# Attention's x and k turned by DMA, and a third pair of PSUM banks in the second FFN, in a three-stage layer on eight cores

## The chip, the cores and the metric

One Trainium2 chip, 8 cores, one program on all of them. Each core takes one batch row (2048 tokens of 1024 numbers) and all weights; the cores exchange nothing. The time is the device time in microseconds of the slowest core. Engines: TensorE (PE), VectorE (DVE), ScalarE (ACT), GpSimd (POOL), and SP, which only issues DMAs here.

## The reference

```python
x = L0_attn_x                                     # 8 x 2048 x 1024, float32
x = x + 0.5 * ffn(layernorm(x), w_gate, w_up, w_down)
x = x + attention(layernorm(x), Wq, Wk, Wv, Wo, Wg1, Wg2, gamma, beta)
x = x + 0.5 * ffn(layernorm(x), w_gate, w_up, w_down)

# ffn: fp4_linear quantises x and w in blocks of 16 to 4-bit values times a scale
h = silu(fp4_linear(x, w_gate)) * fp4_linear(x, w_up)       # 1024 -> 2816
return fp4_linear(h, w_down)                                # 2816 -> 1024

# attention: 16 heads of 64, no softmax
q, k = rope(silu(x @ Wq)), rope(silu(x @ Wk)); v = x @ Wv
energy = tril(q @ k.T)
out = (energy @ v) * sigmoid(x @ Wg1 @ Wg2)
return (layernorm(out) * gamma + beta) @ Wo
```

## The kernel before

The program is written engine by engine: each engine has one list of instructions in a fixed order, written out by hand, and waits on semaphores (`t.wait_ge(*at(name, key))` waits until the instruction that was given that name by `done` or `landed` has finished). Nothing is reordered, so an instruction that waits holds all that stand behind it on its engine. SP is such an engine as well: its DMAs are issued in the order of `sync_program`, and a wait on SP holds every later DMA. Tokens go in 16 tiles of 128 (NT = 16).

The stages follow one another: quantising and turning the weights beside gate and up of the first FFN (to about 470 us in the profile), the first down projection (to 678), attention (to about 1067), the second FFN (to the end).

The first down projection, `down_tensor` (L591 on): for each tile, 22 blocks of h in `hqT0[i % 2]` against Wd, in two halves of 512 columns, 44 matmuls into one of two PSUM accumulators: tile i uses `(psd, psd2)[i % 2]`, so tile 15 uses psd2. VectorE adds the result to x (`add_x`, `x_added0`, L1372), and SP stores the new x to HBM (`s_x1`, L433). `psd2` lies in the same two banks (0 and 1) as attention's `psP`; `psd` lies in banks 4 and 5. During the last three tiles, attention's first three tiles of x are loaded (`xl`, L449), their statistics taken, and the first two normalised (`attention_normalise`, L1105, writes `xb[c % 2]`, `x_normed`).

Attention works in 8 groups of two chunks; a chunk is one tile. The projections of a group need its normalised x turned: feature blocks on the partitions, in `xnT[g % 2]`. The state update of a chunk (`state`, L809: the running sum of k times v) needs the roped k turned back, in `ktm`. Both turns are done by TensorE: `x_turn` (L703) and `k_turn` (L742) call `turn8` (L687), eight 128x128 transposes against the identity into the one bank `psY`, which ScalarE then copies out (`x_out`, `k_out`, through `bank_out`, L1119, 1024 columns); the normalised output of each chunk goes through the same bank (`y_turn`, copied out by `y_out`). `y_order` lists the uses of `psY` in order, and each use waits until the copy of the one before has ended.

A prologue does group 0: on TensorE x_turn(0), x_turn(1), the eight q and k projections of group 0 with a rotation (the rope's permutation, into the one bank `psR`) after each, values(0,0), values(0,1), k_turn(0,0), k_turn(0,1), gate1(0), x_turn(2), x_turn(3). Beside it VectorE takes statistics(3) and statistics(4) and ScalarE does normalise(2), (3) and (4) between its silus and copies. Then, for chunk c of group g, TensorE's list is (q in the even chunk, k in the odd one):

```python
scores(c, 0)
project(n, g + 1, 0); project(n, g + 1, 1); rotate(n, g + 1, 0)
intra(c, 0); y_turn(c - 1); scores(c, 1)
project(n, g + 1, 2); rotate(n, g + 1, 1)
intra(c, 1); state(c)
gate2(c); project(n, g + 1, 3); rotate(n, g + 1, 2)
x_turn(c + 4)              # while g + 2 < 8
out_proj(c - 1); rotate(n, g + 1, 3)
# after the odd chunk:
values(g + 1, 0); k_turn(g + 1, 0); values(g + 1, 1); k_turn(g + 1, 1); gate1(g + 1)
```

VectorE's list for a chunk is mask, rope, mask, rope, add_state, statistics(c + 5), gate_o with its own statistics, rope, add_out(c - 1), rope. `psP` has two banks, used in turn (`next_P` waits until the use two back has been read). On SP, `attention_traffic` (L504) loads x tiles six ahead (`xl`) as soon as the tile three back has been normalised, the tiles to be added to (`xr`), stores the results to `s_x2`, copies Wd to HBM during the first four chunks and loads the second FFN's weights.

The second FFN has its weights resident. `gate_up1` (L632) is one unit: tile i, column chunk c (five of 512 and one of 256 columns), n = 6i + c, eight matmuls for gate into `psg1[n % 2]` and eight for up into `psu1[n % 2]`; from n = 2 on it waits for `h_made1` of unit n - 2, VectorE's product of silu(gate) and up (`make_h`). SP turns the quantised x and h by DMA here already: `turn_x1` (L459, eight blocks of 128x128) and `turn_h1` (L466, twelve blocks for part A, ten for part B), with `dma_start_transpose`. TensorE's order: units 0 and 1 (before the last chunk's output projection), 2 to 5, then for every tile units of the next tile, `down` of the tile, and so on; the down projection of tile 0 stands behind unit 9. `psT1` is a bank that only the very first x tile uses (`x_turn1(0)`).

Of the kernel before, what the change touches and what calls it, by code (L numbers as in the profile page):

```python
# [19 lines left out]
FFI = 2816  # L20
# [121 lines left out]
def build_program():  # L142
# [65 lines left out]
    hqT0 = [A(f"hqT0_{i}", FFI, BF16) for i in range(2)]  # L208
# [48 lines left out]
    ktm = [A(f"ktm{j}", DM, BF16) for j in range(2)]  # L257
# [87 lines left out]
    psT1 = [PS(f"psT1_{i}", 1024, BF16) for i in (1, 0)][::-1]  # L345
# [157 lines left out]

    def attention_traffic(y):  # L504
# [86 lines left out]
    def down_tensor(t):  # L591
# [6 lines left out]
        for i in range(NT):  # L598
# [6 lines left out]
            ps = (psd, psd2)[i % 2]  # L605
# [19 lines left out]
    def x_turn1(t, i):  # L625
        t.wait_ge(*at("x_quantised", 1, i))
        for s in range(8):
            m = t.transpose(psT1[0][:, s * 128:(s + 1) * 128],
# [3 lines left out]
    def gate_up1(t, i, c):  # L632
# [51 lines left out]
    def attention_tensor(t):  # L684
# [18 lines left out]
        def x_turn(c):  # L703
            t.wait_ge(*at("x_normed", c))
            turn8(lambda s: xb[c % 2][:, s * 128:(s + 1) * 128], 0)

        def project(n, g, u):
# [3 lines left out]
            if u == 0 and n == "q":  # L711
                t.wait_ge(*at("axT_ready", 2 * g + 1))
# [28 lines left out]

        def k_turn(g, j):  # L742
            t.wait_ge(*at("qk_rope", (g * 2 + 1) * 4 + 3))
            kf = qkf["k"][g % 2]
            turn8(lambda s: kf[:, s * GTOK + j * 128:s * GTOK + (j + 1) * 128], 0)
# [63 lines left out]
        def state(c):  # L809
            g, j = c // 2, c % 2  # L810
            t.wait_ge(*at("ktm_ready", c))
            t.wait_ge(*at("masked", c, 1, 1))
            for m_ in range(8):
                m = t.matmul(psC[m_ // 4][:, (m_ % 4) * 128:(m_ % 4 + 1) * 128],
                             ktm[j][:, m_ * 128:(m_ + 1) * 128],
# [28 lines left out]
        x_turn(0)  # L844
        x_turn(1)
        t.wait_ge(*at("x_added0", NT - 1))
# [8 lines left out]
        k_turn(0, 0)  # L855
        k_turn(0, 1)
        gate1(0)
        x_turn(2)
        x_turn(3)
        for g in range(NG):  # L860
            more = g + 1 < NG
            for j in range(2):
# [25 lines left out]
                if g + 2 < NG:  # L888
                    x_turn(c + 4)
# [41 lines left out]
    def y_order():  # L931

        out = [("x", 0), ("x", 1), ("k", 0), ("k", 1), ("x", 2), ("x", 3)]
        for g in range(NG):
            for c in (2 * g, 2 * g + 1):
                if c >= 1:
                    out += [("y", c - 1)]
                if g + 2 < NG:
                    out += [("x", c + 4)]
            if g + 1 < NG:  # L940
                out += [("k", 2 * g + 2), ("k", 2 * g + 3)]
        return out + [("y", NT - 1)]
# [123 lines left out]
    def x_out1(s, i):  # L1066
        s.wait_ge(*at("turned1", i))
        done(s.copy(z["xqT"][i][:], psT1[0][:]), "xT_ready1", i)

    def ffn_scalar(s, f):  # L1070
# [8 lines left out]
        def silu(i, c):  # L1079
# [5 lines left out]
            done(s.activation(z["sg"][n % 2][:, 0:mw], psg1[n % 2][:, 0:mw], AF.Silu),  # L1085
# [27 lines left out]
    def attention_scalar(s):  # L1113
        def normalise(c):
            attention_normalise(s, c)

        def bank_out(dst, u, name=None, *key):
            s.wait_ge(*at("y_bank", u))
            done(s.copy(dst, psY[:].rearrange("p (k q) -> p k q", q=128)), "y_bank_free", u)  # L1119
            if name:  # L1120
                S.same(("y_bank_free", u), (name,) + key)

        def x_out(c):
            g, j = c // 2, c % 2
            if g >= 2:
                s.wait_ge(*at("P", PUSE[("g1", g - 2, 0)]))
            dst = xnT[g % 2][:].rearrange("p (k q) -> p k q", q=GTOK)[:, :, j * 128:(j + 1) * 128]
            bank_out(dst, YUSE[("x", c)], "axT_ready", c)

        def k_out(c):  # L1130
            if c >= 2:
                s.wait_ge(*at("state_mm", c - 2))
            bank_out(ktm[c % 2][:].rearrange("p (k q) -> p k q", q=128), YUSE[("k", c)],
                     "ktm_ready", c)
# [61 lines left out]
        x_out(0)  # L1196
        x_out(1)
# [9 lines left out]
        k_out(0)  # L1207
        k_out(1)
        g1_out(0)
        normalise(3)  # L1210
        x_out(2)
        x_out(3)
        normalise(4)
        for g in range(NG):
            more = g + 1 < NG
            for j in range(2):
# [14 lines left out]
                if g + 2 < NG:  # L1231
                    x_out(c + 4)
# [8 lines left out]
            if more:  # L1241
                v_out(2 * g + 2)
                k_out(2 * g + 2)
                v_out(2 * g + 3)
                k_out(2 * g + 3)
# [4 lines left out]
    def block_inverse(v, tag, src, nb, bm, sh, iv, *key):  # L1250

        done(v.tensor_reduce(bm[:, 0:nb], wb(src), AX.X, ALU.max, apply_absolute_value=True),  # L1252
             tag + "_max", *key)
        v.wait_ge(*at(tag + "_max", *key))
        done(v.tensor_scalar(sh[:, 0:nb], bm[:, 0:nb], HSC, HMIN, ALU.mult, ALU.max),
             tag + "_sh", *key)
        v.wait_ge(*at(tag + "_sh", *key))
# [23 lines left out]
    def up_vector(v):  # L1281
        def statistics(i):
# [4 lines left out]
            done(v.bn_stats(st6[:, 6:12], xin0[i % 4][:, 512:1024]), "x_stats0", i)  # L1287
            v.wait_ge(*at("x_stats0", i))
# [78 lines left out]
    def down_vector(v):  # L1367
        def add_x(i):
# [3 lines left out]
            done(v.scalar_tensor_tensor(x[:], (psd, psd2)[i % 2][:], 0.5, x[:],  # L1372
# [15 lines left out]
    def statistics1(v, i):  # L1388
# [5 lines left out]
        done(v.bn_stats(z["st6"][:, 6:12], x[:, 512:1024]), "x_stats1", i)  # L1394
# [370 lines left out]
```

## Time and profile before

| what | us |
|---|---|
| median of 3 runs | 1545.1 |
| lowest and highest run | 1540.7, 1552.4 |
| the profiled execution | 1543.0 |
| its span on its slowest core (core 1) | 1541.5 |
| spans of the eight cores | 1525.8 to 1541.5 |
| TensorE busy | 1335.9 (87%) |
| VectorE busy | 1118.4 (73%) |
| ScalarE busy | 738.3 (48%) |
| GpSimd busy | 347.6 (23%) |

All rows of the trace are of one execution on core 1, whose times count from the start of its span. In a timeline a row is: start, duration, engine (SPq is SP's queue of DMAs, PEld TensorE's weight loads), line, operation, out<-in, shapes, count, and in brackets how long the engine had been idle before it and what ended that. Matmuls overlap, so a row of many ends a little after the next one starts. The granted clock (PEclk) is 1.00 at 2.4 GHz and 0.50 at 1.2 GHz.

### The profile page before, as it was taken

What the parts mean: (1) busy time and instruction counts of PE and PEld (TensorE: products, weight loads), DVE (VectorE), ACT (ScalarE), POOL (GpSimd) and SP (SyncE); (2) the same over time, 40 slices, a digit from 0 to 9 for tenths busy, and PEclk for the clock granted to TensorE, in tenths of its full rate; (3) what the DMA queues carried; (4) which work ended last, traced back from release to release, by engine and by line L of the source; (5) the groups of instructions that cost most, each with busy time, mean ns of one, the idle gap of its engine ahead of it and who ended that gap; (6) DMA issues with size and microseconds to landing.
All of it is one profiled execution on the core that took longest, in us unless ns stands there. A gap on an engine that the chain in (4) does not pass through costs nothing.

```text
span 1541.5 us, 25511 instructions; the slowest of 8 cores (1525.8 to 1541.5 us)
## 1 busy us (share of the span) xinstructions
PE 1335.9 (87%) x8328; PEld 723.4 (47%) x8328; DVE 1118.4 (73%) x1518; ACT 738.3 (48%) x934; POOL 347.6 (23%) x365
## 2 busy tenths in 40 slices
PE   0465889999896999897999999967999999999995
PEld 0232334555553544455665666633444444444442
DVE  7985886888756999925667776645778778778772
ACT  5684555888743655524555555533233232233320
POOL 5541222665522232301122221110000000000000
PEclk9978999999997999998999999989999999999998
DMA  6459897687852589714232231174331421322211
GB/s 198 144 172 198 174 166 226 181 255 248 260 187 84 200 270 314 263 69 144 93 121 105 112 127 56 56 250 156 89 74 54 98 62 53 98 62 61 77 49 46
DMA packets 115489, 217.89 MB, mean 141 GB/s; under 512 B 68064, under 2 KB 70368, under 8 KB 110368
## 3 DMA queue, kind: packets, MB, share of 16 engines
q1 hardware_dynamic: 114816, 207.62, 42.5%
q0 software_dynamic: 544, 8.65, 4.7%
q8 instruction: 69, 1.13, 0.3%
q14 instruction: 60, 0.49, 0.1%
HBM read 143.89 MB, written 73.92 MB: 141 GB/s over the span
## 4 chain that ended last, share of the span: by engine, by line
PE 59%; DVE 20%; DMA 8%; issue 7%; ACT 2%; DVEq 1%; SPq 1%; POOL 0%; ACTq 0%; POOLq 0%
PE psd L666 10%; PE psg L650 10%; PE psu L650 10%; PE psP L716 6%; DMA s_h<-hc 6%; PE psg L586 5%; PE psu L586 5%; PE psP L737 4%; PE psd L610 3%; DVE bmh L1252 3%; DVE hq L1270 2%; DVE wbm L1252 2%; PE psP L830 2%; PE psT L560 2%; DVE wq L1270 1%
## 5 line engine op out<-in xcount | busy, mean ns | idle before, releaser
L1609 POOL TENSOR_TENSOR wl<-wl,wiv 128x1024 f32<-128x1024 f32 (+1 forms) x68 | 175.3, 2577 | 145.5 <-DVE wiv L1258 145.5
L586 PE MATMUL psg<-Wcg,xqT 128*128 128x512 bf16 (+1 forms) x768 | 178.8, 378 | 6.5 <-DVE hc L1317 4.2
L650 PE MATMUL psg<-Wg,xqT 128*128 128x512 bf16 (+1 forms) x768 | 169.7, 364 | 7.0 <-DVE hB L1422 2.9
L586 PE MATMUL psu<-Wcu,xqT 128*128 128x512 bf16 (+1 forms) x768 | 172.6, 369 | 0.0
L650 PE MATMUL psu<-Wu,xqT 128*128 128x512 bf16 (+1 forms) x768 | 169.3, 364 | 0.0
L666 PE MATMUL psd<-Wd,hqT 128*128 128x512 bf16 x704 | 156.4, 382 | 11.3 <-DMA hqT<-hqB 11.3
L610 PE MATMUL psd<-Wd,hqT 128*128 128x512 bf16 x704 | 159.5, 383 | 0.0
L1085 ACT ACTIVATE sg<-psg 128x512 f32<-128x512 f32 x96 | 53.5, 559 | 197.4 <-PE psg L650 195.9
L560 PE MATMUL psT<-ident,wq 128*128 128x128 bf16 x528 | 45.7, 236 | 95.2 <-DVE wq L1270 68.8
L650 PEld LDWEIGHTS psg<-Wg,xqT 128*128 128x128 bf16 x768 | 75.3, 98 | 85.3 <-issue 9.3
L586 PEld LDWEIGHTS psu<-Wcu,xqT 128*128 128x128 bf16 x768 | 77.0, 100 | 81.6 <-issue 6.8
L666 PEld LDWEIGHTS psd<-Wd,hqT 128*128 128x128 bf16 x704 | 69.2, 98 | 95.8 <-issue 14.0
L650 PEld LDWEIGHTS psu<-Wu,xqT 128*128 128x128 bf16 x768 | 75.6, 98 | 78.7 <-issue 3.1
L586 PEld LDWEIGHTS psg<-Wcg,xqT 128*128 128x128 bf16 x768 | 74.8, 101 | 76.7 <-issue 18.5
L1642 POOL TENSOR_SCALAR rs<-mv 128x1 f32<-128x1 f32 x32 | 6.8, 214 | 459.2 <-DVE mv L1396 377.9
L610 PEld LDWEIGHTS psd<-Wd,hqT 128*128 128x128 bf16 x704 | 68.3, 99 | 78.0 <-issue 3.6
L1317 DVE TENSOR_TENSOR hc<-sg,psu 128x512 f32<-128x512 f32 x96 | 60.6, 636 | 60.6 <-ACT sg L996 21.8
L1516 DVE TENSOR_TENSOR sTm<-psC,mask 128x512 bf16<-128x512 f32 x64 | 41.2, 686 | 67.2 <-PE psC L779 66.9
L560 PEld LDWEIGHTS psT<-ident,wq 128*128 128x128 bf16 x528 | 37.3, 105 | 111.3 <-issue 102.4
L1609 POOL TENSOR_TENSOR hin<-hin,ivh0B 128x1280 f32<-128x1280 f32 x16 | 53.4, 3340 | 159.0 <-DVE ivh0B L1258 159.0
L1270 DVE SCALAR_TENSOR_TENSOR wq<-wl,wsh 128x1024 bf16<-128x1024 bf16 (+1 forms) x68 | 82.0, 1205 | 9.2 <-ACT wl L961 9.1
L1252 DVE TENSOR_REDUCE wbm<-wl 128x64 f32<-128x1024 f32 (+1 forms) x68 | 80.3, 1181 | 10.9 <-DMA wl<-wdown 6.9
(133 smaller groups left out, 2402.7 us busy)
## 6 DMA issues: line engine op xcount, KB each, us to landing
hin<-s_h SPq DMA_DIRECT2D x16, 1408.0 KB, 9.9
s_h<-hc SPq DMA_DIRECT2D x80, 256.0 KB, 5.5
xin<-x SPq DMA_DIRECT2D x32, 512.0 KB, 8.9
wl<-wgate SPq DMA_DIRECT2D x22, 512.0 KB, 4.4
wl<-wup SPq DMA_DIRECT2D x22, 512.0 KB, 4.5
wl<-wdown SPq DMA_DIRECT2D x16, 512.0 KB, 5.1
s_x<-xin SPq DMA_DIRECT2D x16, 512.0 KB, 7.6
xl<-s_x SPq DMA_DIRECT2D x16, 512.0 KB, 7.3
```

The costliest lines, as they stand in the source:

```text
L560: m = t.transpose(psT[u % 2][:, s * 128:(s + 1) * 128], src[:, (s0 + s) * 128:(s0 + s + 1) * 128], ident[:])
L586: m = t.matmul(ps[n % 3][:, 0:mw], xqT0[i][:, kk * 128:(kk + 1) * 128], Wc[w][c % 3][:, kk * mw:(kk + 1) * mw], start=(kk == 0), stop=(kk ...
L610: m = t.matmul(ps[:, hf * 512:(hf + 1) * 512], hqT0[i % 2][:, kk * 128:(kk + 1) * 128], Wd0[:, kk * DM + hf * 512:kk * DM + (hf + 1) * 512 ...
L650: m = t.matmul(ps[n % 2][:, 0:mw], xT[:, kk * 128:(kk + 1) * 128], z["W" + w][:, DK * m0 + kk * mw:DK * m0 + (kk + 1) * mw], start=(kk == ...
L666: m = t.matmul(psd1[:, hf * 512:(hf + 1) * 512], z["hqT"][:, kk * 128:(kk + 1) * 128], z["Wd"][:, kk * DM + hf * 512:kk * DM + (hf + 1) * ...
L716: m = t.matmul(ps[:, e * 256:(e + 1) * 256], aw[n][:, kk * DM + m_ * 128:kk * DM + (m_ + 1) * 128], xnT[g % 2][:, kk * GTOK:(kk + 1) * GTO ...
L737: m = t.matmul(ps[:], xnT[g % 2][:, kk * GTOK + j * 128:kk * GTOK + (j + 1) * 128], aw["v"][:, kk * DM + hf * 512:kk * DM + (hf + 1) * 512 ...
L1085: done(s.activation(z["sg"][n % 2][:, 0:mw], psg1[n % 2][:, 0:mw], AF.Silu), f"silu{f}", n)
L1252: done(v.tensor_reduce(bm[:, 0:nb], wb(src), AX.X, ALU.max, apply_absolute_value=True), tag + "_max", *key)
L1270: done(v.scalar_tensor_tensor(wb(dst), low[:, :, :, 0], P_64, over16(sh, nb), ALU.mult, ALU.mult), tag + "_quantised", *key)
L1317: done(v.tensor_tensor(hc[n % 4][:, 0:mw], sg0[n % 2][:, 0:mw], psu0[n % 3][:, 0:mw], ALU.mult), "h_made0", n)
L1609: done(g.tensor_tensor(wb(x), wb(x), over16(iv, nb), ALU.mult), scaled or name + "_scaled", *key)
```

## The change

SP turns attention's x and k by DMA, as the second FFN does its own. `turn_x(c)` turns a normalised tile straight from `xb` into its blocks of `xnT`; the blocks of one tile lie there 256 elements apart, as the other tile of the group stands between them. `turn_k(g)` turns the whole k of a group (16 blocks) at once into one `ktm`. TensorE's `x_turn` and `k_turn` and ScalarE's copies `x_out` and `k_out` go; `psY` serves `y_turn` alone. Tiles 0 and 1 are turned in the last step of `down_traffic`, tiles 2 and 3 between the loads of xl 3, 4 and 5, k of group 0 after them, and from then on, in step c of the loop, k of group c/2 (even c) and x of tile c + 4, ahead of that step's loads and stores. normalise(c) waits for the turn of tile c - 2. `psd` and `psd2` change places, so tile 15 of the first down projection uses `psd`, and attention's first projection waits for the add of tile 14 and no longer for that of tile 15. In the second FFN `psg1` and `psu1` get a third bank each (the third up bank is the one of the first x tile's turn), and a unit waits for h of the unit three back.

```diff
     def down_traffic(y):
         for k in range(NT + 2):
+            if k == NT + 1:
+                turn_x(y, 0)
+                turn_x(y, 1)
...
+    def turn_x(y, c):
+        g, j = c // 2, c % 2
+        y.wait_ge(*at("x_normed", c))
+        if c < 2:
+            y.wait_ge(*at("down0", NT - 2))
+        elif c < 4:
+            y.wait_ge(*at("hq_made0", NT - 1, "B"))
+        else:
+            y.wait_ge(*at("P", PUSE[("g1", g - 2, 0)]))
+        dst = xnT[g % 2][:].rearrange("p (k q) -> p k q", q=GTOK)[:, :, j * 128:(j + 1) * 128]
+        landed(y.dma_start_transpose(out=dst, in_=xb[c % 2][:]), f"ax_turned{c % 4}", c)
+
+    def turn_k(y, g):
+        y.wait_ge(*at("qk_rope", (g * 2 + 1) * 4 + 3))
+        if g >= 1:
+            y.wait_ge(*at("state_mm", 2 * g - 1))
+        landed(y.dma_start_transpose(out=by_block(ktm[:]), in_=qkf["k"][g % 2][:]),
+               "k_turned", g)
...
         for c in range(3, 6):
             y.wait_ge(*at("x_normed", c - 3))
             landed(y.dma_start(out=xl[c % 3][:], in_=s_x1[rows(c), :]), f"ld_xl{c % 3}", c)
+            if c < 5:
+                turn_x(y, c - 1)
+        turn_k(y, 0)
         for c in range(NT):
+            if c >= 2 and c % 2 == 0:
+                turn_k(y, c // 2)
+            if c + 4 < NT:
+                turn_x(y, c + 4)
...
-            ps = (psd, psd2)[i % 2]
+            ps = (psd2, psd)[i % 2]
...
-        if n >= 2:
-            t.wait_ge(*at("h_made1", n - 2))
+        if n >= 3:
+            t.wait_ge(*at("h_made1", n - 3))
...
+        if n == 2:
+            t.wait_ge(*at("y_bank_free", YUSE[("y", NT - 1)]))
...
-                m = t.matmul(ps[n % 2][:, 0:mw], xT[:, kk * 128:(kk + 1) * 128],
+                m = t.matmul(ps[n % 3][:, 0:mw], xT[:, kk * 128:(kk + 1) * 128],
...
             if u == 0 and n == "q":
-                t.wait_ge(*at("axT_ready", 2 * g + 1))
+                for c in (2 * g, 2 * g + 1):
+                    t.wait_ge(*at(f"ax_turned{c % 4}", c))
...
-            t.wait_ge(*at("ktm_ready", c))
+            t.wait_ge(*at("k_turned", g))
...
-        x_turn(0)
-        x_turn(1)
-        t.wait_ge(*at("x_added0", NT - 1))
+        t.wait_ge(*at("x_added0", NT - 2))
...
-        k_turn(0, 0)
-        k_turn(0, 1)
         gate1(0)
-        x_turn(2)
-        x_turn(3)
+        t.wait_ge(*at("x_added0", NT - 1))
...
-                if g + 2 < NG:
-                    x_turn(c + 4)
...
                 values(g + 1, 0)
-                k_turn(g + 1, 0)
                 values(g + 1, 1)
-                k_turn(g + 1, 1)
                 gate1(g + 1)
...
         if c >= 2:
-            s.wait_ge(*at("y_bank", YUSE[("x", c - 2)]))
+            s.wait_ge(*at(f"ax_turned{(c - 2) % 4}", c - 2))
```

The rest of the diff takes the copies out of ScalarE's lists, lets some semaphores of VectorE and GpSimd share a name, and swaps the places of the two `hqT0` tiles in SBUF.

## Rows read from the trace of the kernel before

**Rows 1.** The page: its head and the chain that ended last

```profile
span 1541.5 us, 25511 instructions; the slowest of 8 cores (1525.8 to 1541.5 us)
...
PE 59%; DVE 20%; DMA 8%; issue 7%; ACT 2%; DVEq 1%; SPq 1%; POOL 0%; ACTq 0%; POOLq 0%
```

**Rows 2.** Stretches, busy us: PE, PEld, DVE, ACT, POOL; then PEclk, DMA share, GB/s

```profile
1100.00:1525.00 425.00, 414.32 (x2039) 199.22 (x2036) 316.86 (x360) 121.34 (x143) 15.69 (x52) 0.99 0.27 68
```

**Rows 3.** Timeline, TensorE from the first down projection into attention

```profile
663.36 14.41 PE L610 MATMUL psd<-Wd,hqT 128*128 128x512 bf16 x66
...
681.32 3.65 PE L716 MATMUL psP<-xnT,awq 128*128 128x256 bf16 x32 [1.25 <-ACT xnT L1119]
```

**Rows 4.** Timeline, VectorE: the add of tile 14

```profile
668.45 1.23 DVE L1372 SCALAR_TENSOR_TENSOR xin<-psd,xin 128x1024 f32<-128x1024 f32 x1 [9.50 <-PE psd L610]
```

**Rows 5.** Timeline, SP's queue: last load of Wd, a turn of ten blocks

```profile
1070.45 0.50 SPq L545 DMA_DIRECT2D Wd<-s_wd  x1
...
1092.53 1.34 SPq L474 DMA_TRANSPOSE hqT<-hqB  x1
```

**Rows 6.** Issues of DMA: count, KB each, median us from issue to landing

```profile
Wd<-s_wd SPq DMA_DIRECT2D x1, 3584.0 KB, 12.0
...
Wd<-s_wd SPq DMA_DIRECT2D x1, 2048.0 KB, 28.2
...
xqT<-xq SPq DMA_TRANSPOSE x15, 2.8
```

**Rows 7.** Turns of h, then loads of xl

```profile
DMA to landing us min/median/max: 3.0/3.2/4.5
...
DMA to landing us min/median/max: 3.2/7.3/12.6
```

**Rows 8.** Timeline, attention's prologue on four engines

```profile
699.26 7.07 PE L737 MATMUL psP<-awv,xnT 128*128 128x512 bf16 x32
...
704.50 0.69 DVE L1476 BATCH_NORM_STATS2 a<-xl 128x6 f32<-128x512 f32 x1 [1.91 <-POOL ars L1648]
...
706.90 1.24 ACT L1110 ACTIVATE xb<-xl,ars 128x1024 bf16<-128x1024 f32 x1
...
707.71 0.19 POOL L1648 TENSOR_TENSOR ars<-ars 128x1 f32<-128x1 f32 x1
...
716.10 5.77 PE L716 MATMUL psP<-xnT,awq 128*128 128x256 bf16 x32 [0.70 <-ACT xnT L1119]
...
721.70 0.38 PE L729 MATMUL psR<-qs,p128t 128*128 128x512 bf16 x1
```

**Rows 9.** Timeline, from one group of attention to the next

```profile
797.11 0.43 DVE L1507 TENSOR_TENSOR kf<-qc,qr 128x512 bf16<-128x512 bf16 x1
...
799.07 0.61 PE L692 MATMUL psY<-ident,kf 128*128 128x128 bf16 x8
...
799.51 3.62 PE L737 MATMUL psP<-awv,xnT 128*128 128x512 bf16 x16
...
802.97 0.61 PE L692 MATMUL psY<-ident,kf 128*128 128x128 bf16 x8
...
803.51 1.06 PE L752 MATMUL psP<-xnT,wg1b 128*64 128x256 bf16 x8
...
812.31 0.61 PE L814 MATMUL psC<-vt,ktm 128*128 128x128 bf16 x8
```

**Rows 10.** Timeline, TensorE at the end of an even chunk

```profile
777.64 0.38 PE L729 MATMUL psR<-qs,p128t 128*128 128x512 bf16 x1 [0.47 <-DVE qr L1500]
```

**Rows 11.** Timeline, TensorE in the second FFN: units 2, 6, first down

```profile
1069.69 1.89 PE L650 MATMUL psg<-Wg,xqT 128*128 128x512 bf16 x8 [2.68 <-DVE hA L1422]
...
1084.83 2.76 PE L650 MATMUL psg<-Wg,xqT 128*128 128x512 bf16 x8 [2.87 <-DVE hB L1422]
...
1100.32 9.66 PE L666 MATMUL psd<-Wd,hqT 128*128 128x512 bf16 x44
```

**Rows 12.** Stretches, as in rows 2, behind the loads of Wd

```profile
1082.00:1084.00 2.00, 0.00 (x0) 0.00 (x0) 1.90 (x5) 0.00 (x0) 0.00 (x0) 1.00 0.04 9
```

More of the change, by code:

```diff
@@ L207, in build_program @@
     hq0 = A("hq0", FFI, BF16)
-    hqT0 = [A(f"hqT0_{i}", FFI, BF16) for i in range(2)]
+    hqT0 = [A(f"hqT0_{i}", FFI, BF16) for i in (1, 0)][::-1]
     bmh0 = A("bmh0", 96, F32)
@@ L256, in build_program @@
     yb = A("yb", DM, BF16)
-    ktm = [A(f"ktm{j}", DM, BF16) for j in range(2)]
+    ktm = A("ktm", DK * GTOK, BF16)
     qs = [A(f"qs{i}", 512, BF16) for i in range(2)]
@@ L344, in build_program @@
         psu1.append(PS(f"psu1_{i}", 512, F32))
-    psT1 = [PS(f"psT1_{i}", 1024, BF16) for i in (1, 0)][::-1]
+    both = ExitStack()
+    psg1.append(PS("psg1_2", 512, F32))
+    psu1.append(both.enter_context(nc.psum_tensor("psu1_2", [128, 512], F32)))
+    both.close()
+    psT1 = both.enter_context(nc.psum_tensor("psX1", [128, 1024], BF16))
+    both.close()
     pst.close()
@@ L627, in x_turn1 @@
         for s in range(8):
-            m = t.transpose(psT1[0][:, s * 128:(s + 1) * 128],
+            m = t.transpose(psT1[:, s * 128:(s + 1) * 128],
                             z["xq"][:, s * 128:(s + 1) * 128], ident[:])
@@ L931, in y_order @@
     def y_order():
[L933 to L942, printed above, removed]
+        return [("y", c) for c in range(NT)]
     PUSE = {u: i for i, u in enumerate(p_order())}
@@ L1067, in x_out1 @@
         s.wait_ge(*at("turned1", i))
-        done(s.copy(z["xqT"][i][:], psT1[0][:]), "xT_ready1", i)
+        done(s.copy(z["xqT"][i][:], psT1[:]), "xT_ready1", i)
     def ffn_scalar(s, f):
@@ L1084, in silu @@
                 s.wait_ge(*at(f"h_made{f}", n - 2))
-            done(s.activation(z["sg"][n % 2][:, 0:mw], psg1[n % 2][:, 0:mw], AF.Silu),
+            done(s.activation(z["sg"][n % 2][:, 0:mw], psg1[n % 3][:, 0:mw], AF.Silu),
                  f"silu{f}", n)
@@ L1115, in normalise @@
             attention_normalise(s, c)
[L1117 to L1134, printed above, removed]
         def y_out(c):
@@ L1252, in block_inverse @@
         done(v.tensor_reduce(bm[:, 0:nb], wb(src), AX.X, ALU.max, apply_absolute_value=True),
-             tag + "_max", *key)
-        v.wait_ge(*at(tag + "_max", *key))
+             "block_max", tag, *key)
+        v.wait_ge(*at("block_max", tag, *key))
         done(v.tensor_scalar(sh[:, 0:nb], bm[:, 0:nb], HSC, HMIN, ALU.mult, ALU.max),
-             tag + "_sh", *key)
-        v.wait_ge(*at(tag + "_sh", *key))
+             "block_sh", tag, *key)
+        v.wait_ge(*at("block_sh", tag, *key))
         done(v.reciprocal(iv[:, 0:nb], sh[:, 0:nb]), tag + "_inv", *key)
@@ L1286, in statistics @@
             v.bn_stats(st6[:, 0:6], xin0[i % 4][:, 0:512])
-            done(v.bn_stats(st6[:, 6:12], xin0[i % 4][:, 512:1024]), "x_stats0", i)
-            v.wait_ge(*at("x_stats0", i))
+            done(v.bn_stats(st6[:, 6:12], xin0[i % 4][:, 512:1024]), "stats", "x0", i)
+            v.wait_ge(*at("stats", "x0", i))
             done(v.bn_aggr(mv0[:], st6[:]), "x_var0", i)
@@ L1371, in add_x @@
             v.wait_ge(*at(f"ld_xin0_{i % 4}", NT + i))
-            done(v.scalar_tensor_tensor(x[:], (psd, psd2)[i % 2][:], 0.5, x[:],
+            done(v.scalar_tensor_tensor(x[:], (psd2, psd)[i % 2][:], 0.5, x[:],
                                         ALU.mult, ALU.add), "x_added0", i)
@@ L1393, in statistics1 @@
         v.bn_stats(z["st6"][:, 0:6], x[:, 0:512])
-        done(v.bn_stats(z["st6"][:, 6:12], x[:, 512:1024]), "x_stats1", i)
-        v.wait_ge(*at("x_stats1", i))
+        done(v.bn_stats(z["st6"][:, 6:12], x[:, 512:1024]), "stats", "x1", i)
+        v.wait_ge(*at("stats", "x1", i))
         done(v.bn_aggr(z["mv"][:], z["st6"][:]), "x_var1", i)
@@ L1476, in attention_statistics @@
         v.bn_stats(a6[:, 0:6], x[:, 0:512])
-        done(v.bn_stats(a6[:, 6:12], x[:, 512:1024]), "a_stats", c)
-        v.wait_ge(*at("a_stats", c))
+        done(v.bn_stats(a6[:, 6:12], x[:, 512:1024]), "stats", "a", c)
+        v.wait_ge(*at("stats", "a", c))
         done(v.bn_aggr(amv[:], a6[:]), "a_var", c)
@@ L1544, in gate_o @@
             v.bn_stats(o6[:, 0:6], og[:, 0:512])
-            done(v.bn_stats(o6[:, 6:12], og[:, 512:1024]), "o_stats", c)
-            v.wait_ge(*at("o_stats", c))
+            done(v.bn_stats(o6[:, 6:12], og[:, 512:1024]), "stats", "o", c)
+            v.wait_ge(*at("stats", "o", c))
             done(v.bn_aggr(omv[:], o6[:]), "o_var", c)
@@ L1640, in inverse_root @@
     def inverse_root(g, mv, r, eps, tag, key):
-        done(g.tensor_scalar(r[:, 0:1], mv[:, 1:2], eps, None, ALU.add), tag + "_a", *key)
-        g.wait_ge(*at(tag + "_a", *key))
-        done(g.tensor_tensor(r[:, 1:2], r[:, 0:1], mhalf[:], ALU.pow), tag + "_b", *key)
-        done(g.tensor_scalar(r[:, 3:4], mv[:, 0:1], -1.0, None, ALU.mult), tag + "_c", *key)
-        g.wait_ge(*at(tag + "_b", *key))
-        g.wait_ge(*at(tag + "_c", *key))
+        done(g.tensor_scalar(r[:, 0:1], mv[:, 1:2], eps, None, ALU.add), "var_eps", tag, *key)
+        g.wait_ge(*at("var_eps", tag, *key))
+        done(g.tensor_tensor(r[:, 1:2], r[:, 0:1], mhalf[:], ALU.pow), "inv_std", tag, *key)
+        done(g.tensor_scalar(r[:, 3:4], mv[:, 0:1], -1.0, None, ALU.mult), "neg_mean", tag, *key)
+        g.wait_ge(*at("inv_std", tag, *key))
+        g.wait_ge(*at("neg_mean", tag, *key))
         done(g.tensor_tensor(r[:, 2:3], r[:, 3:4], r[:, 1:2], ALU.mult), tag, *key)
```

21 lines of the change are left out of this document (2 added, 19 removed).

## The prediction

> **What bounds the kernel now.** I read the page first, then the table of stages, then the timelines of the seams where the change works. The page gives TensorE 59% of the chain that ended last and VectorE 20% [rows 1]. The table of stages says where that holds: in the second FFN from 1100 to 1525 us TensorE is busy 414 of 425 us at a granted clock of 0.99 [rows 2]. Nothing can be won there, but all that reaches that stretch earlier comes out earlier at the end. So the question is how much earlier down(0) of the second FFN starts, at 1100.32 now. Three seams stand ahead of it: the way from the first down projection into attention, the step from one group of attention to the next, and the first tiles of the second FFN.
>
> **Seam 1, into attention.** Now: the last down matmuls end at 677.8 [rows 3]; then two turns on TensorE, each copied out by ScalarE, and the first projection starts at 681.32 [rows 3]. After: tiles 0 and 1 are turned by SP. Their last condition is the store of tile 14, queued ahead of them on SP, which needs the add of tile 14, done at 669.7 [rows 4]; both tiles were normalised before that. An issue of a turn holds SP 1.3 us (1.34 for ten blocks [rows 5]) and a turn of eight blocks lands 2.8 us after issue [rows 6], never later than 4.5 for the larger turns of the FFN [rows 7]. So the second is issued at about 671.4 and lands between 674.2 and 676. The projection's banks are no longer those of tile 15 (the psd swap), so it doesn't wait for that add. It starts at 677.6: 3.7 us gained, with at least 1.6 us of cover.
>
> The rest of the prologue shifts by 3.7 up to the end of values(0), from 706.2 (699.26 and 7.07 [rows 8]) to 702.5. Now the k turns, gate1 and two x turns follow one another with ScalarE copies between, and the next projection starts at 716.10 [rows 8]. After, it waits for x tiles 2 and 3, which SP turns in its order: turn 2, load xl 4, turn 3, load xl 5, turn k 0. Turn 2 waits for normalise(2), now 706.90 to 708.14 [rows 8], then 703.2 to 704.4; normalise(3) ends at 705.9. Turn 3 is issued at 706.2 and lands at 709.0 to 710.7. This idles TensorE for some 5.5 us; the projection runs at the lower clock as it does now (5.77 us for 32 [rows 8]), so only the start counts: 716.1 less 709.4 is 6.7 us.
>
> What is late next is xl 4. Its load is moved behind turn 2, to 705.9, and VectorE's statistics(4), the first mask queued behind them, and ScalarE's normalise(4), with the first silu of group 1 behind it, all wait for it. From its landing to the end of its root on GpSimd takes 3.4 us (704.50 to 707.90 [rows 8]), and normalise 1.24 more. xl loads land after 3.2, 7.3 or 12.6 us (least, median, most [rows 7]); the engines are nearly empty here, so I take 3.7. Then normalise(4) ends at 714.2 and the silu at 714.8, while the first rotation, now at 721.70 [rows 8], would come at 715.0: nothing lost. At 7.3 the silu ends at 718.4 and the seam gains 3.3. I take 6.2, bounds 3.3 and 6.7 (12.6 is a rival).
>
> **Seam 2, group to group.** Between groups TensorE does values, k turn, values, k turn, gate1 without a pause. Removing the turns takes 0.44 (799.07 to 799.51) and 0.54 (802.97 to 803.51) [rows 9], 0.98 a group, seven times: 6.9 us. VectorE is idle there until the scores come, so it starts as much earlier. The k turn that takes their place is issued once the last rope of the group is done, at 797.5, and first read by state at 812.31, then 811.3 [rows 9]: 13.8 us of cover. It has 16 blocks; eight take 2.8 us and the turns of ten and twelve at most 4.5 [rows 6, 7], so I estimate 4 to 5 us and a cost of nothing.
>
> The x turns inside the chunks I count at nothing: after such a turn and the output projection, TensorE waits 0.47 us for VectorE's rope before the next rotation [rows 10], and the first mask and projection of the next chunk stand behind VectorE as well. An earlier output projection makes that wait longer. The bound from the other side is 0.44 us for twelve turns, 5.3 us. The 32 ScalarE copies that go are nothing as well: ScalarE waits for others throughout.
>
> Every instruction on SP now stands behind the turns. turn x(c+4) waits for gate1 two groups back, so loads of xl and xr go out later than now, by up to a chunk's time. Their users come later still: an xl loaded in step c is read by statistics in chunk c + 1, an xr by the add in chunk c + 1, and the turn that normalise waits for is two tiles back. At half a chunk of cover or more, beside landings of 3 to 13 us [rows 7], I count nothing.
>
> **Seam 3, into the second FFN.** Now unit 2 waits 2.68 us for h of unit 0, which stands behind VectorE's add and grid; unit 6 waits 2.87 us for h of unit 4 and then both its halves run at the lower clock, 2.76 against 1.89 us [rows 11]. With a third bank unit 2 asks for nothing that is late: it starts right behind the output projection, 2.68 earlier, at 1067.0. Unit 6 then needs h of unit 3, and unit 7 that of unit 4. VectorE's chain to unit 4 starts from unit 2's product, so it moves with unit 2, from 1084.7 to 1082.0; TensorE, at 3.5 us a full unit (16 matmuls, where down takes 9.66 us for 44 [rows 11]) and half of that for unit 5, comes to unit 7 at 1082.7. The wait goes, and the two slow halves with it: 2.68 + 2.87 + 2 × 0.87 = 7.3, and TensorE would reach down(0) at 1093.0 and not 1100.32 [rows 11]. What is late next is hB of tile 0: its turn, issued at 1092.53 now [rows 5], comes 2.7 earlier, 1089.8, and lands 3.2 later (the median [rows 7]) at 1093.0; at 4.5 the gain is 6.0. I take 7.2. From there on the stretch is the full one of [rows 2], where the third bank does nothing.
>
> **The sum.** 6.2 + 6.9 + 7.2 = 20.3 us. The profiled execution took 1543.0 us around a span of 1541.5 [rows 1], 2.1 under the median of the runs, 1545.1. So 1522.7 on its own terms, and 1524.8 against the median.
>
> **A rule against the change.** Rows first: a turn of eight blocks lands in 2.8 us, 0.35 a block [rows 6]. The Trainium skill, "VectorE: DVE Perf Modes", section "The three transpose paths", gives 390 ns for a 128x128 block on TensorE and 1309 ns by the DMA crossbar, and advises TensorE wherever PSUM will do. By that an x turn would take 10.5 us and a k turn 20.9, and state would be 7.1 us late in each group, 50 us more in all. The trace doesn't agree.
>
> **The rivals.**
> The third bank's gain is given back at down(0). The DMA view pairs 28.2 us with the last 2 MB of Wd, issued at 1070.45 [rows 5], and 12.0 with the first part [rows 6]. If so, Wd lands at 1098.7 and seam 3 gains 1.6. Against it: the engines moved 9 GB/s from 1082 to 1084 [rows 12], so the 2 MB were in by then, and the two landings are paired crosswise. The same end has a VectorE chain that doesn't move: 2.7 gained. Sum 14.7 to 15.8: 1529 to 1530.
> xl 4 comes late. At 12.6 us it lands at 718.5, the silu ends at 723.7 and the rotation is 2.0 later than now: seam 1 gives -2.0, the sum 12.1, 1533. For it: the load shares the engines with two turns; against: few bytes move there.
> The x turns in the chunks count: 5.3 more, 1519.5. Against it stands the wait on VectorE [rows 10].
> k turns come too late, the slower side. Place: state of the even chunk, in all seven groups. It costs 7 us for each us beyond 13.8 from issue, and past 16.7 (13.8 + 20.3 / 7) the change is slower than before. At the longest landing of the trace, 28.2 [rows 6], it is 7 × 14.4 = 101 us, 1625. For it: twice the largest x turn, and x tiles written in strided blocks, which no row shows; against: every turn of the FFN is under 4.5 us with loads beside it. The page's price, above, is a case of this rival.
>
> **How the numbers follow.** Forecast 0.62; given back at down(0) 0.14; xl 4 late 0.12; x turns count 0.07; k turns late 0.05. The likeliest gives 1524.8, its own range 1519 to 1530 (bounds of seam 1 and of the landing of hB, and a few us between runs). Taking in the rivals on both sides down to the last 2 in 10, 1515 to 1535. About 1% (15.5 us) is what a measurement of this kernel can tell from no change. Faster by more: the forecast, the x turns and half of the first rival, 0.76; within: the other half and xl 4, 0.19; slower: 0.05.
>
> **What would show it.** Right: the first projection of attention directly behind the last down matmul; the second group's first projection 6 to 7 us earlier, after a wait for a DMA; groups 1 us shorter than now; unit 2 of the second FFN without a wait, no lower clock at unit 6, and down(0) some 20 us earlier than now. Wrong: TensorE waiting for a DMA at the first projection or at state; VectorE waiting for xl at statistics(4) past 711; down(0) waiting for Wd; turns landing over 5 us after issue.

## The result and the profile after

The changed kernel takes 1530.64 us in the median of its runs (lowest 1521.88), the kernel before in the runs beside it 1548.55 (lowest 1540.67). The ratio is 0.9885, 95% interval 0.9852 to 0.9918: faster by 1.15%, or 17.9 us. Some executions of either kernel fall into a slower state of the chip; the ratios and intervals here and below leave them out.

The two profiled executions can't be compared by their spans. Up to the last down projection the two programs differ in little but the places of two pairs of buffers (`psd` and `psd2`, `hqT0`), yet the start of the last matmul of that projection lies at 662 to 677 us before and at 666 to 695 after, depending on the core. In the later run of the changed kernel it lies at 663 to 678, so most of what the spans differ by is scatter of the first stage. What can be compared begins at that point. The views of the tiles Wd, awq and Wg give, for each core, the first and last start of a line's matmuls; on core 1 after the change:

```profile
L644 PE MATMUL psd<-Wd,hqT x704: 379/379/634, 506.1 to 687.8; 128*128 128x512 bf16 x176
...
L749 PE MATMUL psP<-xnT,awq x512: 269/273/421, 688.0 to 987.3; 128*128 128x256 bf16 x171
...
L686 PE MATMUL psg<-Wg,xqT x768: 272/379/634, 1051.3 to 1506.3; 128*128 128x512 bf16 x160, 128*128 128x256 bf16 x32
...
L702 PE MATMUL psd<-Wd,hqT x704: 376/379/634, 1093.5 to 1530.1; 128*128 128x512 bf16 x176
```

Median over the eight cores, in us:

| stretch | before | after | predicted gain | gain |
|---|---|---|---|---|
| last down matmul to first projection | 3.9 | 0.2 | 3.7 | 3.7 |
| last down matmul to second FFN ("attention") | 373.6 | 363.4 | 13.1 | 10.2 |
| second FFN to its first down projection ("head") | 49.4 | 42.1 | 7.2 | 7.3 |
| first to last down projection ("rest") | 436.4 | 436.6 | 0 | -0.2 |
| all behind the last down matmul | 859.5 | 842.2 | 20.3 | 17.3 |

The cores agree within 0.1 us in the head and mostly within 1 in attention, so single profiles tell parts of a microsecond here where whole times don't: a second profile of the changed kernel (the last run below) gave 363.3, 42.2 and 436.6. The line of the page that answers to [rows 1] has more TensorE in the chain that ended last (64% after 59%), and a little less VectorE and DMA.

```profile
PE 64%; DVE 19%; issue 7%; DMA 6%; ACT 3%; DVEq 1%; SPq 0%; POOL 0%; ACTq 0%; POOLq 0%
```

The timeline of core 1 shows all three seams:

```profile
688.01 3.66 PE L749 MATMUL psP<-xnT,awq 128*128 128x256 bf16 x32
...
713.59 1.24 ACT L1120 ACTIVATE xb<-xl,ars 128x1024 bf16<-128x1024 f32 x1
...
714.97 1.22 SPq L522 DMA_TRANSPOSE xnT<-xb  x1
...
716.28 0.52 SPq L537 DMA_DIRECT2D xl<-s_x  x1
716.95 1.22 SPq L522 DMA_TRANSPOSE xnT<-xb  x1
...
718.87 5.18 SPq L528 DMA_TRANSPOSE ktm<-kf  x1
720.78 0.69 DVE L1457 BATCH_NORM_STATS2 a<-xl 128x6 f32<-128x512 f32 x1 [11.50 <-DMA xl<-s_x]
...
721.69 6.57 PE L749 MATMUL psP<-xnT,awq 128*128 128x256 bf16 x32 [7.35 <-DMA xnT<-xb]
...
801.72 7.07 PE L770 MATMUL psP<-awv,xnT 128*128 128x512 bf16 x32 [0.75 <-DVE xr L1537]
...
803.77 1.62 SPq L528 DMA_TRANSPOSE ktm<-kf  x1
...
808.72 1.06 PE L780 MATMUL psP<-xnT,wg1b 128*64 128x256 bf16 x8
...
817.51 0.61 PE L842 MATMUL psC<-vt,ktm 128*128 128x128 bf16 x8
...
1067.29 1.89 PE L686 MATMUL psg<-Wg,xqT 128*128 128x512 bf16 x8
...
1079.39 1.89 PE L686 MATMUL psg<-Wg,xqT 128*128 128x512 bf16 x8
...
1093.48 2.75 PE L702 MATMUL psd<-Wd,hqT 128*128 128x512 bf16 x12
```

Seam 1: the first projection follows the down matmuls at once, where [rows 3] had 1.25 us of idle ahead of it, and two turns before that. But the first projection of group 1 then waits 7.35 us for the turn of x tile 3 and runs at the lower clock. Seam 2: the 32 matmuls of values run through, and gate1 follows 7.00 us after they began (808.72 less 801.72). In the kernel before, where [rows 9] have two turns among them, it was 7.89: gate1 starts at 803.51, the first half of values here:

```profile
795.62 3.61 PE L737 MATMUL psP<-awv,xnT 128*128 128x512 bf16 x16 [0.75 <-DVE xr L1556]
```

The wait of 0.75 us for VectorE ahead of values is the same in both. The turn of k is issued 13.7 us before the state that reads it, and the state doesn't wait. Seam 3: units 2 and 6 start without a wait and take 1.89 us, where [rows 11] had waits of 2.68 and 2.87 us and a unit at 2.76.

The stretches around the wait, in the columns of [rows 2], show its second cost:

```profile
714.50:721.50 7.00, 0.00 (x0) 0.00 (x0) 0.72 (x2) 1.73 (x3) 0.00 (x0) 0.71 0.82 164
721.70:724.70 3.00, 3.00 (x15) 2.14 (x16) 1.82 (x4) 0.36 (x1) 1.21 (x4) 0.50 1.13 234
724.70:727.70 3.00, 3.00 (x16) 2.14 (x15) 0.43 (x1) 1.37 (x2) 0.00 (x0) 0.50 0.66 148
728.50:731.50 3.00, 2.96 (x43) 2.28 (x39) 2.81 (x6) 0.97 (x2) 0.00 (x0) 1.00 0.88 216
```

TensorE does nothing for 7 us, and in the 6 us behind that the granted clock (the third number from the end) is 0.50, the lower of the two levels (1.2 GHz); then 1.00 (2.4 GHz). So a projection of 3.66 us takes 6.57. In the kernel before, this projection was slow as well (5.77 [rows 8]).

The views of the tiles ktm and xnT give issue to landing, least, median and most:

```profile
DMA to landing us min/median/max: 3.7/3.8/8.8
...
DMA to landing us min/median/max: 2.8/2.8/4.6
```

In the median, sixteen blocks of k land in 3.8 us and eight blocks of x in 2.8, into a destination in strides as well. The longest k turn (8.8) is the first one, issued at 718.87 behind two x turns and two loads; nothing waits for it. The turn of tile 3 took 4.6, and 4.8 to 5.2 on the other cores.

### The profile page after: what moved, and what is told of

Read it like the earlier page. It is cut to its first block, busy times and chain, and to the rows that moved or that the text cites. A ratio compares the mean times of both kernels' runs of the same rounds, so it can differ in the third digit from the quotient of the medians.

```text
span 1542.3 us, 24925 instructions; the slowest of 8 cores (1512.9 to 1542.3 us)
## 1 busy us (share of the span) xinstructions
PE 1343.7 (87%) x8072; PEld 715.9 (46%) x8072; DVE 1127.6 (73%) x1518; ACT 708.9 (46%) x902; POOL 341.6 (22%) x365
## 4 chain that ended last, share of the span: by engine, by line
PE 64%; DVE 19%; issue 7%; DMA 6%; ACT 3%; DVEq 1%; SPq 0%; POOL 0%; ACTq 0%; POOLq 0%
PE psd L702 10%; PE psg L686 10%; PE psu L686 10%; PE psg L620 7%; PE psu L620 7%; PE psP L749 6%; PE psd L644 4%; PE psP L770 4%; DMA s_h<-hc 3%; DVE bmh L1233 2%; DVE hq L1251 2%; PE psT L594 2%; DVE wbm L1233 2%; PE psP L858 2%; DVE wq L1251 1%
## 5 line engine op out<-in xcount | busy, mean ns | idle before, releaser
L1590 POOL TENSOR_TENSOR wl<-wl,wiv 128x1024 f32<-128x1024 f32 (+1 forms) x68 | 168.0, 2470 | 174.9 <-DVE wiv L1239 174.9
L620 PE MATMUL psg<-Wcg,xqT 128*128 128x512 bf16 (+1 forms) x768 | 191.2, 397 | 7.6 <-DVE hc L1298 5.3
L620 PE MATMUL psu<-Wcu,xqT 128*128 128x512 bf16 (+1 forms) x768 | 183.9, 387 | 0.0
L1251 DVE SCALAR_TENSOR_TENSOR wq<-wl,wsh 128x1024 bf16<-128x1024 bf16 (+1 forms) x68 | 90.2, 1327 | 15.7 <-ACT wl L971 15.3
L1660 POOL TENSOR_TENSOR Sb<-S,bmask 128x1024 bf16<-128x1024 f32 x15 | 32.0, 2130 | 220.6 <-DVE S L1513 210.4
```

Of the source, the lines that this page charges most:

```text
L620: m = t.matmul(ps[n % 3][:, 0:mw], xqT0[i][:, kk * 128:(kk + 1) * 128], Wc[w][c % 3][:, kk * mw:(kk + 1) * mw], start=(kk == 0), stop=(kk ...
L1251: done(v.scalar_tensor_tensor(wb(dst), low[:, :, :, 0], P_64, over16(sh, nb), ALU.mult, ALU.mult), tag + "_quantised", *key)
L1590: done(g.tensor_tensor(wb(x), wb(x), over16(iv, nb), ALU.mult), scaled or name + "_scaled", *key)
```

## The experiments

My theory after the result: the third bank and the k turns did what was forecast, the x turns inside the chunks cost and gain nothing, and what was missing lies in the wait for the turn of tile 3. In the diffs, "-" is the changed kernel (or the one named).

**The third bank.** Taken out of the changed kernel (`n % 3` to `n % 2`, `h_made1` of n - 3 to n - 2), and put alone into the kernel before.

> The changed kernel with gate and up of the second FFN back on two PSUM banks. My theory: the third bank alone made the head of the second FFN (first gate unit to the first down projection, median over the cores) 42.1 us instead of 49.4; so it goes back to 49.0 to 49.6, both waits of TensorE on h (2.7 and 2.9 us) are there again, and from the first gate unit to the end it is 7.2 us longer than in the changed kernel; attention stays at 363.4. Rival A: the earlier arrival in the second FFN did it (weights, turned x), then the head stays near 42 to 44. Rival B: the gain is given back at the down projections, then the head is 7 longer but the rest 3 to 7 shorter than 436.6.

> The kernel before with the third bank alone. My theory: the parts add, so the head of the second FFN goes from 49.4 to 42.1 here too, attention stays at 373.6 and the first down projection to the end at 436.4: 7.3 us in all of about 1548. Rival: the bank pays only with what the rest of the change frees (attention's scratch, its last wait on psY), then less than 4 us of it is seen.

Measured: without it, attention 363.1, head 49.5, rest 436.4, ratio to the kernel before 0.9931 (0.9917 to 0.9946). Alone: attention 373.7, head 42.1, rest 436.6, ratio 0.9955 (0.9938 to 0.9972), 7 us. The waits of TensorE in the first, from 1035 to 1100 us of core 1:

```profile
PE psP L858 <- ACT yT L1135: 3.3, 1, 3.3
PE psg L686 <- DVE hB L1403: 2.9, 1, 2.9
PE psg L686 <- DVE hA L1403: 2.8, 1, 2.8
```

The two waits on h are back, as in [rows 11]; the changed kernel has neither. The bank is worth 7.3 to 7.4 us in the head with or without the rest of the change, and 0.2 at most is given back behind it.

**k on TensorE again**, x by DMA: two `turn8` of k behind the halves of `values`, copies on ScalarE, `turn_k` gone.

> The changed kernel with k turned on TensorE again (8 blocks behind each half of a group's values, ScalarE copies them out), x still by DMA. My theory: the k turns between the groups cost TensorE 0.98 us a group, so the period of a group is 42.0 + 0.9 to 1.0, and attention 363.4 + 6.5 to 7 = 370. Rival: ScalarE's copies beside the values cost more than TensorE's blocks, so the period is that of the kernel before and the x turns save nothing, or more; then attention is 372 or more. Other rival: the 0.9 of the group came from the x turns, and attention stays at 364 to 365.

Measured: attention 370.3, so 6.9 us come from k. The first scores of groups 2 to 5 follow each other every 42.9 us on core 1, as in the kernel before (42.9); in the changed kernel every 42.0. The k turns account for the whole shortening of a group.

**x tiles 4 to 15 on TensorE again**, the rest by DMA:

```diff
+                if g + 2 < NG:
+                    x_turn(c + 4)
                 if more and c >= 1:
                     out_proj(c - 1)
```

> The changed kernel with x tiles 4 to 15 turned on TensorE again inside the chunks (8 blocks ahead of each output projection, ScalarE copies them), tiles 0 to 3 and k by DMA. My theory: they lie in the time in which TensorE waits for the rotation of k or q (0.47 to 1.2 us a chunk), so attention stays at 363.4, up to 364.5; the wait of TensorE for the rotated table product falls by 5 us in all. Rival: the 12 turns count on the path, 12 x 0.44 = 5.3 us, attention 368.7.

Measured: attention 363.4 in the median, no change (two cores are at 366, and there the turn of tile 3 took 7.0 and 7.2 us). Where the 12 turns went shows in TensorE's waits for VectorE between 760 and 1000 us of core 1 (in all, times, longest), first without and then with them:

```profile
PE psR L762 <- DVE qr L1481: 8.2, 9, 0.9
```

```profile
PE psR L767 <- DVE qr L1510: 3.9, 9, 0.5
```

Nine waits of 0.9 us become nine of 0.43. The 0.48 us of a turn (4.3 / 9) is paid out of a wait that is there anyway; ScalarE's copies cost nothing either.

**The turn of k held back**, for groups 1 to 7, until the first or the second scores of its group:

```diff
             if c >= 2 and c % 2 == 0:
+                y.wait_ge(*at("scored", c, 0))    # in the other run 1
                 turn_k(y, c // 2)
```

> The changed kernel with the turn of k of groups 1 to 7 held back until the first scores of the group are done: issued 810.1 instead of 803.8 on core 1, with 7.4 us left to the state that reads it. My theory: it lands in 3.8 to 5 us, 2 us or more before the state, so nothing moves: attention 363.4 within 0.6. Rival: the turn takes longer than its landing tells when transfers lie beside it (8.8 us was seen once), then states wait and attention is 1 to 3 us longer a group, 370 or more.

> The same, but held back until the second scores of the group: issued 815.2 on core 1, 2.3 us before the state that reads it. My theory: it lands 1.5 us after the state could start (3.8 us) and each of 7 groups is 1.0 to 1.6 us longer, attention 370 to 375; TensorE shows a wait for ktm at the state. Rival: the state is late by that but catches up within the group (rotation and gating behind it have slack), then attention stays at 363.4 to 366.

Measured: 363.0 with the first scores, no change, with 5.3 us as the median landing. With the second scores 377.1, which is 13.7 more, and more than I had expected. Its timeline on core 1:

```profile
796.83 1.63 SPq L528 DMA_TRANSPOSE ktm<-kf  x1
...
800.88 0.61 PE L843 MATMUL psC<-vt,ktm 128*128 128x128 bf16 x8 [1.71 <-DMA ktm<-kf]
801.42 0.60 PE L791 MATMUL psP<-wg2b,g 64*128 64x512 bf16 x2
...
802.64 3.51 PE L750 MATMUL psP<-xnT,awq 128*128 128x256 bf16 x16 [0.62 <-ACT th L1176]
```

The state waits 1.7 us, nothing catches up, and here too the matmuls behind the wait run slower: 16 take 3.51 us instead of 1.91, at a granted clock of 0.52 from 802.60 to 806.10. It isn't so after each of these waits: behind the one that ended at 933.07, 1.72 us long, the same 16 took 1.91. On average a group costs 2.0 us for a wait of 1.7 to 2.1.

**x tile 4 loaded ahead of the turns.**

```diff
         for c in range(3, 6):
+            if c == 5:
+                turn_x(y, 2)
+                turn_x(y, 3)
             y.wait_ge(*at("x_normed", c - 3))
             landed(y.dma_start(out=xl[c % 3][:], in_=s_x1[rows(c), :]), f"ld_xl{c % 3}", c)
-            if c < 5:
-                turn_x(y, c - 1)
```

> The changed kernel with the loads of x tiles 3 and 4 ahead of the turns of tiles 2 and 3 in SP's order. Theory A: the turn of tile 3 lands 4.7 us after its issue because the load of x tile 4 is issued in front of it; then it lands in 2.8 to 3.0, issued 0.7 earlier, the first projection of group 1 starts 2 to 2.6 us earlier and attention is 361 instead of 363.4. Theory B: it lands late because it follows the turn of tile 2 by 2 us; then it lands in 4.5 again, the projection starts 0.7 earlier, and attention is 362.7 to 363.4. Theory C: the transfers issued behind it (load of tile 5, turn of k) hold it up; then it lands in 4 to 4.7 as well, and B and C stay apart only in a kernel where nothing follows it.

Measured: attention 360.2, 3.2 us less; ratio 0.987 (0.9854 to 0.9887). The timeline of core 1:

```profile
701.50 2.61 SPq L522 DMA_TRANSPOSE xnT<-xb  x2
704.20 0.51 SPq L540 DMA_DIRECT2D xl<-s_x  x1
704.81 3.77 SPq L528 DMA_TRANSPOSE ktm<-kf  x1
705.81 5.67 PE L750 MATMUL psP<-xnT,awq 128*128 128x256 bf16 x32 [4.94 <-DMA xnT<-xb]
```

The second of the two turns is issued 1.4 us behind the first, 2.9 us before the projection starts; it lands in 2.8 us on all eight cores. The load of tile 5 and the turn of k still follow it. So neither the turn ahead (B) nor what follows (C) had held it up: theory A, with the projection 2.4 us earlier and 0.9 us faster. The order alone isn't what counts, though. In the run with k on TensorE the same load stands ahead of the turn, but it was issued 2.9 us earlier and not 0.7, and on seven cores the turn lands in 2.8 us too. On core 6, where that load needed 5.75 us, the turn landed 1.1 us behind it, after 3.9; in the changed kernel it landed 0.9 us behind it (core 1).

**Tiles 2 and 3 normalised earlier** as well:

```diff
                 silu(n, 0, u)
+            normalise(2 if n == "q" else 3)
         v_out(0)
         v_out(1)
-        normalise(2)
...
         g1_out(0)
-        normalise(3)
         normalise(4)
...
                 rope(n, 0, u)
+                if (n, u) == ("q", 3):
+                    statistics(3)
-        statistics(3)
         statistics(4)
```

> As the run with both loads first, and ScalarE normalises tiles 2 and 3 behind the silus of group 0's q and k instead of behind the values, VectorE's statistics of tile 3 behind the rotations of q. Both turns land some 3 us or more before TensorE wants them. My theory: what is left of the seam into attention is the 7.35 us wait for the turn of tile 3 and the low clock behind it (32 matmuls 6.57 us instead of 3.65), so attention is 363.4 - 7.4 = 356.0 or, with the clock, down to 353.1; the whole kernel 0.9835 to 0.982 of the kernel before, where the changed kernel had 0.9885. Rival A: VectorE's queue (statistics among the rotations, mask of chunk 0) takes the wait over: attention 360 or more. Rival B: the gain is given back later at a load that is not in time (scale of the second FFN's weights): attention 356 or less, the second FFN longer than 42.1 + 436.6 by some us.

Measured: attention 353.3, head 42.1, rest 436.7. That is 10.1 less than the changed kernel, the wait (7.35) and the slow clock (2.9) together, and nothing is given back. The same projection on core 1:

```profile
686.40 1.22 SPq L522 DMA_TRANSPOSE xnT<-xb  x1
...
694.05 3.67 PE L750 MATMUL psP<-xnT,awq 128*128 128x256 bf16 x32
```

Its whole time has a ratio of 0.9874 (0.9827 to 0.9921); with the scatter of the first stage that interval is too wide to tell it from the changed kernel. The last pair of runs below does.

**Undoing the two halves of the early first projection.** In one run the turns of tiles 0 and 1 are issued behind the last store of the down projection instead of ahead of it; in the other the two accumulators are swapped back, so that the projections' banks wait for the last add:

```diff
-            ps = (psd2, psd)[i % 2]
+            ps = (psd, psd2)[i % 2]
...
-        t.wait_ge(*at("x_added0", NT - 2))
+        t.wait_ge(*at("x_added0", NT - 1))
```

> The changed kernel with the turns of x tiles 0 and 1 issued behind the last down projection's add and store instead of ahead of them. My theory: their early issue is what lets the first projection follow the last down matmul at once; late, the first is issued about 2.2 us after that matmul began, the second 1.3 behind it, and with 2.8 to 3.2 us to landing the first projection starts 6.3 to 6.7 us after it instead of 0.2; attention 363.4 + 6.1 to 6.5, or up to 3 more where the clock falls in the gap. Rival: the first silu waits for the last add anyway, so 1.6 of it is hidden and attention is 368 or less.

> The changed kernel with the two PSUM buffers of the first FFN's down projection as before, so the last tile's sum lies in the banks of the first projections. My theory: the first projection waits for VectorE's add of the last tile, starts 1.8 us after the last down matmul began instead of 0.2, and attention is 1.6 longer, 365.0. Rival: the first silu waits for that add in either kernel, and later units have slack, so attention moves by less than 0.8.

Measured: with late turns the first projection starts 6.9 us after the last down matmul and attention is 372.8, 9.4 more; with the old accumulators 2.2 us after and 365.8, 2.4 more where I had expected 1.6 (the cores scatter from 363.6 to 367.0). In the timeline of the first on core 1:

```profile
678.62 2.81 SPq L519 DMA_TRANSPOSE xnT<-xb  x2
...
683.29 6.44 PE L748 MATMUL psP<-xnT,awq 128*128 128x256 bf16 x32 [6.62 <-DMA xnT<-xb]
```

6.7 us of later start and 2.8 of slow clock (6.44 instead of 3.66) make up the 9.4. Neither rival holds: a silu that waits for the add hides none of it. Without their early issue the x turns would have cost more than the two turns on TensorE that they replace.

**A wait further on.** In chunk 0 TensorE waits 4.7 us for VectorE's rotation, which stands behind the gating. Here VectorE rotates first; this goes on top of the early normalising, and the changed kernel ran once more on the same chip.

```diff
+                if c == 0:
+                    rope(n, g + 1, 2)
                 gate_o(c)
```

> The kernel with tiles 2 and 3 normalised early, and VectorE rotates the third unit of group 1's q ahead of chunk 0's gating. My theory: the wait of 4.7 us of TensorE for VectorE in chunk 0 falls to about 1.8, the low clock behind it gets shorter (32 matmuls 5.41 us, down to 3.67 at best), so attention is 353.3 - 2.9 to - 4.6 = 349 to 350.5; the whole kernel about 0.980 of the kernel before. Rival: the gating 1.7 us later makes the normalised y late for TensorE's turn in chunk 1, which takes the gain back: attention 352.5 to 354.

> The changed kernel once more, on the chip of the kernel with the earlier rotation, for a comparison of the two times: attention 363.4, head of the second FFN 42.1, ratio 0.985 to 0.992; the other one 13 us less.

Measured: attention 353.4, not 349 to 350.5: the rival's outcome, though by another way. TensorE's wait falls to 2.4 and the next chunk starts 2.5 us earlier, but its second scores come at 49.4 us as without the edit. On core 1:

```profile
702.64 0.38 PE L763 MATMUL psR<-qs,p128t 128*128 128x512 bf16 x1 [2.40 <-DVE qr L1481]
...
707.90 1.24 ACT L1185 ACTIVATE yb<-th,ors 128x1024 bf16<-128x1024 f32 x1 [7.07 <-POOL ors L1632]
...
711.01 0.38 PE L763 MATMUL psR<-qs,p128t 128*128 128x512 bf16 x1 [2.41 <-ACT qs L1149]
```

The gating's output is normalised by ScalarE at 707.90, and behind that stand the silus of k for which TensorE then waits 2.41 us. This is read from the timeline alone; no run moves the normalising. The whole time tells the two kernels apart: 0.9823 (0.9807 to 0.9839), against 0.9878 (0.9859 to 0.9897) for the changed kernel on the same chip. The intervals don't touch; the difference is 8.5 us of about 1545, and 9.9 by the attention stretch, not 13. Since the rotation adds nothing to that stretch (353.4 after 353.3), this is the gain of normalising early: a version that beats both kernels.

## Why the prediction was right, and where it missed

Forecast were 1524.8 us, 20.3 less than the 1545.1 of the runs then shown. Measured are 1530.64, 17.9 less than 1548.55. Of the 5.8 us between the two times, 3.5 are the median that I started from, which was lower than that of the later runs; the rest is the sum. So the time lies 0.6 us above the forecast's own range (1519 to 1530), inside the wide one and next to the time of the first rival (1529 to 1530). By the time alone the two can't be told apart; the stretches do it.

**Seam 3** (7.2): 7.3, and the bank alone gives it. Units 2 and 6 lost their waits. The turn of hB is what is late next, as forecast, by about 0.3 us: issued at 1090.12, it lands 3.0 later, and down(0) starts at 1093.48, 2.00 us after the start of the eight matmuls ahead of it, where 1.73 is the usual step. The rival that this gain would be given back at the last part of Wd is out: the head has its 7.3, the rest has the same length and no wait for Wd appears. The rival, and the answer to it, stood on a wrong reading of [rows 6]. The kernel loads Wd in two parts, and the one issued last is the larger one, 3584 KB, with a landing of 12.0 us (13.7 in the changed kernel, so at 1084.5, 9 us ahead of down(0)). The 28.2 us are those of the 2048 KB issued at 1016.37. The rows weren't paired crosswise; I had taken one load for the other, and the 1098.7 of the rival had no ground.

**Seam 2** (6.9): 6.0 to 6.9. A group is 0.9 us shorter and not 0.98: I had added up the steps from a turn's start to the start that follows it, but from values to gate1 it is 7.89 before and 7.00 after, so 0.09 of the last step stays behind values too. The scores of the last group's first chunk come 9.8 us earlier on core 1 (counted from the last down matmul, 327.1 instead of 336.9), 3.8 of it from seam 1, so the groups gave 6.0; with k put back by itself it is 6.9 in all. The k turn lands in 3.8 us where I had 4 to 5, and its cover holds: with 6.5 of the 13.7 us taken away nothing moves. The rival's price, 7 us for each late microsecond, gives 11.9 to 14.7 for the 1.7 to 2.1 us by which it was late in the run with the second scores; 13.7 were measured.

**The x turns in the chunks** (nothing): nothing, shown by putting them back. That ScalarE's copies are worth nothing is shown there too, for those of x.

**Seam 1** (6.2): 3.8. This is the step that failed in size. Its first half held to the tenth: 3.7 us earlier, with the early turns and the swap of the accumulators both needed. Then I took the turn of tile 3 to land 2.8 to 4.5 us after its issue, 6.7 us ahead of where the projection had started. On core 1, counted from the last down matmul, the projection came at 33.9 instead of 38.7, 4.8 us earlier, and as it ran slower than before (6.57 instead of 5.77) the scores of chunk 1 came 3.8 earlier. The turn needed 4.6 us from issue to landing because the load of x tile 4 is issued between the two turns; with that load ahead of both, it needs 2.8 and the seam gives 3.8 + 3.2 = 7.0, so the forecast of 6.2 went with the landing that I had assumed. I had also written that only the start counts, as the low clock is the same; the slow matmuls took 0.8 longer here. xl 4 itself was as late as feared in part (statistics(4) waits until 720.78, 11.50 us), but what follows from it, the normalise and the silu, was still ahead of the rotation that needs them. The more important miss is one of view: I took the seam as a choice between 6.7 and 3.3, and didn't ask what else stood between the last add and the turn. normalise(2) sits behind the values' copies on ScalarE for no reason in the data; moved up, the seam gives 14 us.

**The rule weighed.** The turn of k lands in 3.8 us for 16 blocks, which is 0.24 a block. The Trainium skill, "VectorE: DVE Perf Modes", section "The three transpose paths", gives 1309 ns for one block by the DMA crossbar; by that estimate the k turn would take 20.9 us and each state wait 7. The trace doesn't agree: no state waits, and a group is shorter by 0.9.

## What to carry to other kernels

A turn that moves from TensorE to DMA is worth its TensorE time only where TensorE was the last to be ready: between groups it was, inside the chunks VectorE was, and there the same edit gave nothing. A moved transfer costs what its queue does to it, so look at what is issued just ahead of it and at how early its input could be made; both were free to change here and together worth more than the k turns (10.1 us against 6.9). Count a wait of TensorE at the start of a stage at its length plus the slower matmuls behind it.

## What I had not expected of the hardware

A load of 512 KB issued 0.7 us ahead of a turn of eight blocks moved its landing from 2.8 to 4.6 us, while another turn 1.4 us ahead of it and a load and a larger turn behind it did not. Such a load isn't the only thing that can: on core 1 of the changed kernel the x turns issued at 809.86, 851.88 and 893.90 took 4.4, 4.6 and 4.2 us, though the k turn ahead of each had landed. What held these up stays open; nothing waited for them.

A wait of TensorE as short as 1.7 us was followed by 16 matmuls at 3.51 instead of 1.91 us; waits of 4.3 (in the run with k on TensorE), 4.9, 6.6 and 7.35 us by 32 matmuls at 6.44, 5.67, 6.44 and 6.57 instead of 3.66. So the slow stretch isn't in proportion to the wait, and after one wait of 1.72 us there was none. What a wait really cost was up to 1.4 times its length (9.4 for 6.7).

The issue of a turn held SP longer when other transfers were pending: 1.62 us for 16 blocks of k in the middle of attention, 5.18 behind two turns and two loads.
